# A cross-attention kernel: halved query projections, an earlier guard, a split residual and a reordered output

**Trace summary.** The page is one execution under the profiler, slowest core; times in us unless marked ns, Lnnn a source line. Parts: engine busy times, 40 slices in busy tenths (PEclk is TensorE's granted clock), DMA queues, the critical chain, the costliest instruction groups (busy, mean ns, idle before and its releaser), DMA issues.

```text
span 68.6 us, 1199 instructions; the slowest of 8 cores (67.5 to 68.6 us)
## 1 busy us (share of the span) xinstructions
PE 53.5 (78%) x384; PEld 24.5 (36%) x384; DVE 29.5 (43%) x78; ACT 36.4 (53%) x46; POOL 3.8 (6%) x11
## 2 busy tenths in 40 slices
PE   0999739988997698999999899898959999911000
PEld 0334127425343222535522212322419668800000
DVE  2000002069800550842488889883607028566000
ACT  2500040679779989985966996987950005040000
POOL 4400000000000000000000000000000006060000
PEclk9999999999999999999999999999999999999755
DMA  0797898100000000000000000000000000043000
GB/s 0 195 259 155 181 236 324 69 0 0 0 0 0 0 0 10 0 0 0 0 10 0 0 0 0 10 0 0 0 0 0 0 10 0 0 153 123 30 19 10
DMA packets 1721, 3.07 MB, mean 45 GB/s; under 512 B 176, under 2 KB 688, under 8 KB 1712
## 3 DMA queue, kind: packets, MB, share of 16 engines
q1 hardware_dynamic: 1712, 2.96, 16.1%
HBM read 2.43 MB, written 0.52 MB: 43 GB/s over the span
## 4 chain that ended last, share of the span: by engine, by line
PE 53%; ACT 14%; DMA 11%; issue 8%; POOL 1%; DVE 1%; SPq 1%; ACTq 0%; DVEq 0%; POOLq 0%
PE scores L276 18%; PE pv L293 16%; ACT probs L450 12%; DMA inputs<-packed 11%; PE scores L319 5%; PE pv L255 3%; PE scores L326 2%; PE scores L321 2%; PE scores L228 2%; PE pv L221 2%; PE pv L305 1%; POOL rstd L701 1%; PE pv L228 1%; SPq L193 1%; ACT k_rows L441 1%
## 5 line engine op out<-in xcount | busy, mean ns | idle before, releaser
L450 ACT ACTIVATE probs<-scores 128x1024 f32<-128x1024 f32 x32 | 31.0, 1024 | 6.2 <-PE scores L276 5.9
L293 PE MATMUL pv<-probs,v_ones 128*32 128x512 f32 (+1 forms) x160 | 16.2, 514 | 0.8 <-ACT probs L450 0.8
L276 PE MATMUL scores<-q_high,k_parts 32*128 32x512 f32 x48 | 6.1, 492 | 1.4 <-ACT probs L450 1.4
L293 PEld LDWEIGHTS pv<-probs,v_ones 128*32 128x32 f32 x160 | 4.0, 108 | 7.4 <-issue 6.4
L424 ACT ACTIVATE squares<-scores 128x257 f32<-128x257 f32 x4 | 1.5, 386 | 8.4 <-PE scores L326 8.4
L276 PEld LDWEIGHTS scores<-q_high,k_parts 32*128 32x128 f32 x48 | 2.4, 181 | 9.9 <-issue 9.9
L331 PE MATMUL pv<-warm 128*128 128x512 bf16 x10 | 4.4, 626 | 1.9 <-DVE warm L648 1.9
L558 DVE STREAM_TRANSPOSE turned<-pv 128x512 f32<-128x512 f32 (+1 forms) x5 | 3.0, 606 | 5.5 <-PE pv L293 5.5
L701 POOL TENSOR_TENSOR rstd<-var,minus_half 128x1 f32<-128x1 f32 x4 | 2.1, 548 | 57.0 <-ACT squares L424 57.0
L276 PE MATMUL scores<-q_rows,k_rows 16*128 16x512 f32 x32 | 4.6, 637 | 0.6 <-ACT probs L450 0.6
L276 PE MATMUL scores<-q_low,k_parts 16*128 16x512 f32 x48 | 5.0, 393 | 0.0
(11 more groups left out here) (61 smaller groups left out, 53.2 us busy)
## 6 DMA issues: line engine op xcount, KB each, us to landing
inputs<-packed SPq DMA_DIRECT2D x4, 256.0 KB, 7.9
inputs<-packed SPq DMA_DIRECT2D x1, 390.0 KB, 3.7
inputs<-packed SPq DMA_DIRECT2D x1, 384.0 KB, 6.1
inputs<-packed SPq DMA_DIRECT2D x1, 320.0 KB, 8.7
vectors<-vectors_in SPq DMA_DIRECT2D x1, 256.0 KB, 6.4
out<-result SPq DMA_DIRECT2D x1, 256.0 KB, 2.3
out<-result SPq DMA_DIRECT2D x2, 128.0 KB, 1.9
```

Of the source, the lines that this page charges most:

```text
L276: last = nc.tensor.matmul(score_bank(n, j), keys[:, kt * P:(kt + 1) * P], queries, start=i == 0, stop=i == terms - 1)
L293: last = nc.tensor.matmul(context_bank(g, q0, q1)[LANES * j:LANES * (j + 1)], v_ones[:, kt, GROUP * g + j, :], probs[:, n % PROBS, j, q0:q ...
L450: nc.scalar.activation(probs[:, n % PROBS, 2 * part:2 * part + 2, :], scores[:, s % SLOTS], ACT.Exp, scale=SCORE_SCALE).then_inc(probs_rea ...
```

**Timings so far.**

| what | us |
|---|---|
| median of 3 runs (lowest to highest) | 70.87 (70.75 to 70.97) |
| the profiled execution's own time | 71.41 |
| its span, slowest of 8 cores (range 67.5 to 68.6) | 68.6 |
| busy PE / weight loads / ACT / DVE / POOL | 53.5 / 24.5 / 36.4 / 29.5 / 3.8 |
| last exponential ends | 50.66 |
| last product of the output ends | 59.87 |
| last result written by VectorE | 62.23 |
| guard known | 63.68 |
| load of 390 KB / 384 KB / 256 KB x4 / 320 KB: issue to landing | 3.7 / 6.1 / 7.9 (median) / 8.7 |

**Reference program.**

```python
B, Sq, Skv, D_MODEL, N_HEADS, D_K = 8, 512, 512, 256, 16, 16
Q = (query @ Wq.T + bq).reshape(B, Sq, N_HEADS, D_K).transpose(0, 2, 1, 3)
K = (key_value @ Wk.T + bk).reshape(B, Skv, N_HEADS, D_K).transpose(0, 2, 1, 3)
V = (key_value @ Wv.T + bv).reshape(B, Skv, N_HEADS, D_K).transpose(0, 2, 1, 3)
scores = jnp.einsum('bhqd,bhkd->bhqk', Q, K) / np.sqrt(D_K)
attn = jax.nn.softmax(scores, axis=-1)
context = jnp.einsum('bhqk,bhkd->bhqd', attn, V).transpose(0, 2, 1, 3).reshape(B, Sq, D_MODEL)
output = context @ W_o.T + b_o
x = output + query
mu = jnp.mean(x, axis=-1, keepdims=True)
var = jnp.mean(jnp.square(x - mu), axis=-1, keepdims=True)
return (x - mu) / jnp.sqrt(var + LN_EPS) * ln_gamma + ln_beta
```

**Modification.**

- The loads are packed so that the queries come in halves. `w_q1` comes with the first load, and the second brings `w_k0` with the first half of the context. The second block's query projection moves from the loop ahead of it; `k0`'s second half moves behind `score(0)`. There are 6 warm-up products, not 10.
- The value bias is added where the values are copied, so the product of output weights and value bias goes.
- The guard no longer reads the sums. It takes the largest absolute value of each row of keys and queries, multiplies the two, sums over a head's 16 rows on TensorE, and compares the largest of those with a limit, in the middle of the loop. `attend(8)` waits for it.
- The residual is kept as a high and a low fp32r part, and so its product with the centring matrix becomes two fp32r products in place of one fp32 product.
- The last group's `attend` runs in halves within the loop, its last exponentials are taken by halves of queries over four banks, and the output products of all four tiles follow together.
- The fallback handles four query tiles at once; its loop has 16 passes, not 64.

The diff, without the fallback, the names and the host's packing:

```diff
-WARM_UP = 10
+WARM_UP = 6
...
-SUM_LIMIT = 2.0 ** 60
+BOUND_LIMIT = 0.98 * 64.0 / SCORE_SCALE
...
-PIECES = (("w_q0", D), ("columns", 12), ("x_0", S), ("x_1", S), ("w_k0", D), ("ctx_0", S), ("ctx_1", S),
-          ("w_v", C * D), ("w_k1", D), ("w_q1", D), ("w_o", C * D), ("ident", P))
-LOADS = (("w_q0", "x_0"), ("x_1", "w_k0"), ("ctx_0", "ctx_0"), ("ctx_1", "ctx_1"), ("w_v", "w_v"), ("w_k1", "w_q1"),
-         ("w_o", "ident"))
-VECTORS = ("gamma", "beta")
+PIECES = (("w_q0", D), ("w_q1", D), ("columns", 8), ("x_0", S), ("w_k0", D), ("ctx_0", S), ("x_1", S), ("ctx_1", S),
+          ("w_v", C * D), ("w_k1", D), ("w_o", C * D), ("ident", P), ("head_sum", HEADS // BLOCKS))
+LOADS = (("w_q0", "x_0"), ("w_k0", "ctx_0"), ("x_1", "x_1"), ("ctx_1", "ctx_1"), ("w_v", "w_k1"), ("w_o", "head_sum"))
+VECTORS = ("v_bias", "gamma", "beta")
-LOWER, V_BIAS, O_BIAS = 4, slice(5, 5 + C), slice(7, 7 + C)
...
+        x_high, x_low = sb("x_high", [P, 2, C, HALF], F32R), sb("x_low", [P, 2, C, HALF], F32R)
+        centre = sb("centre", [P, C, D], F32R)
...
-        q0_bank, k0_first_bank, k0_second_bank = scores[:, 2, 0, :], scores[:, 2, 1, 0:HALF], pv[:, 1, 0:HALF]
-        block1_bank = pv[:, 1, :]
+        q0_banks = scores[:, 2, 0, 0:HALF], scores[:, 2, 1, 0:HALF]
+        k0_banks = pv[:, 1, 0:HALF], pv[:, 1, HALF:S]
+        q1_bank, k1_bank = pv[:, 0, :], pv[:, 1, :]
...
-            for first, last in LOADS:
...
-            sp.dma_start(vectors[:], vectors_in.partition_broadcast(P)).then_inc(vectors_loaded, 16)
...
+            for first, last in LOADS[:5]:
+                load(first, last)
+            sp.dma_start(vectors[:, 0:1], vectors_in[0:1].partition_broadcast(P)).then_inc(v_bias_loaded, 16)
+            for first, last in LOADS[5:]:
+                load(first, last)
+            sp.dma_start(vectors[:, 1:], vectors_in[1:].partition_broadcast(P)).then_inc(vectors_loaded, 16)
...
+            def project(bank, w, source, half, done=None):
                 for c in range(C):
...
+                    last = nc.tensor.matmul(bank, w[:, c], source[half][:, c], start=c == 0, stop=c == C - 1)
+                if done is not None:
+                    last.then_inc(done, 1)
+
+            def project_q0(half):
+                pe.wait_ge(x_loaded[half], 16)
+                project(q0_banks[half], qk_w[Q0], xT, half, q_projected[half])
...
+            def project_q1(half):
+                pe.wait_ge(x_loaded[half], 16)
+                project(q1_bank[:, half * HALF:(half + 1) * HALF], qk_w[Q1], xT, half, q_projected[WHOLE] if half else None)
...
             def attend(n, half=None):
-                pe.wait_ge(probs_ready, 2 * n + 2)
+                pe.wait_ge(probs_ready, 2 * n + 1 + half if n == STEPS - 1 else 2 * n + 2)
-                    pe.wait_ge(bias_summed, 1)
+                    pe.wait_ge(v_ready, T)
+                elif n == 2 * T:
+                    pe.wait_ge(bound_found, 1)
...
-            def multiply_bias():
+            def find_bound():
+                pe.wait_ge(product_ready, 1)
                 pe.wait_ge(o_w_loaded, 16)
-                pe.wait_ge(v_ready, T)
...
+                pe.wait_ge(pv_copied, 1)
+                for b in range(BLOCKS):
+                    last = nc.tensor.matmul(pv[0:1, 0, b * 8:(b + 1) * 8], peak_product[:, b:b + 1], head_sum,
+                                            start=True, stop=True)
+                last.then_inc(bound_summed, 1)
             def output_first(run, t):
                 rows = slice(t * P, (t + 1) * P)
                 pe.wait_ge(y_begun, run * T + t + 1)
+                in_half = slice(t % 2 * P, (t % 2 + 1) * P)
                 for c in range(C):
-                    nc.tensor.matmul(y_bank[t], x_biased[:, c, rows], centre[:, c], start=c == 0, stop=False)
+                    for part in (x_high, x_low):
+                        nc.tensor.matmul(y_bank[t], part[:, t // 2, c, in_half], centre[:, c],
+                                         start=c == 0 and part is x_high, stop=False)
...
-            project_q(0)
+            project_q0(0)
+            project_q1(0)
             project_k0(0)
+            project_q0(1)
+            project_q1(1)
+            score(0)
             project_k0(1)
-            score(0)
+            score(1)
             project_v(0)
-            score(1)
+            score(2)
             project_v(1)
-            score(2)
-            project_k1(0)
             score(3)
-            project_k1(1)
+            project_k1()
             score(4)
-            project_q(1, (0,))
+            attend(0)
+            attend(1)
             score(5)
-            project_q(1, (1,))
+            project_v(2)
             score(6)
-            attend(0)
-            project_v(2)
+            project_v(3)
+            attend(2)
             score(7)
-            attend(1)
-            project_v(3)
...
+            attend(3)
+            score(8)
+            attend(4)
+            attend(5)
+            score(9)
+            attend(6)
+            find_bound()
+            score(10)
+            attend(7)
+            attend(8)
+            score(11)
+            attend(9)
+            score(12)
+            attend(10)
+            attend(11)
+            score(13)
+            attend(12, 0)
+            attend(12, 1)
+            score(14)
+            attend(13, 0)
+            attend(13, 1)
+            score(15)
+            attend(14, 0)
+            attend(14, 1)
+            attend(15, 0)
+            attend(15, 1)
+            pe.wait_ge(x_split, 1)
...
+            for t in range(T):
+                output_first(0, t)
+            for t in range(T):
+                output_last(0, t)
-            sum_sound()
...
-            act.wait_ge(q_projected[0], 1)
-            nc.scalar.activation(q_rows[:, 0], q0_bank, ACT.Identity, bias=qk_bias[:, Q0:Q0 + 1]).then_inc(q_biased[0], 1)
-            act.wait_ge(k_projected[K0_SECOND], 1)
-            nc.scalar.activation(k_rows[:, 0, HALF:S], k0_second_bank, ACT.Identity,
-                                 bias=qk_bias[:, K0:K0 + 1]).then_inc(k_biased[K0_SECOND], 1)
+            for half in range(2):
+                act.wait_ge(q_projected[half], 1)
+                nc.scalar.activation(q_rows[:, 0, half * HALF:(half + 1) * HALF], q0_banks[half], ACT.Identity,
+                                     bias=qk_bias[:, Q0:Q0 + 1]).then_inc(q_biased[half], 1)
-                if s == 8:
-                    act.wait_ge(k_projected[K1_WHOLE], 1)
-                    nc.scalar.activation(k_rows[:, 1], block1_bank, ACT.Identity,
-                                         bias=qk_bias[:, K1:K1 + 1]).then_inc(k_biased[K1_WHOLE], 1)
-                elif s == 12:
-                    act.wait_ge(q_projected[1], 1)
-                    nc.scalar.activation(q_rows[:, 1], block1_bank, ACT.Identity,
-                                         bias=qk_bias[:, Q1:Q1 + 1]).then_inc(q_biased[1], 1)
-                act.wait_ge(scores_ready, s + 1)
+                if s == 0:
+                    act.wait_ge(q_projected[WHOLE], 1)
+                    nc.scalar.activation(q_rows[:, 1], q1_bank, ACT.Identity,
+                                         bias=qk_bias[:, Q1:Q1 + 1]).then_inc(q_biased[WHOLE], 1)
+                elif s == 8:
+                    act.wait_ge(k_projected[WHOLE], 1)
+                    nc.scalar.activation(k_rows[:, 1], k1_bank, ACT.Identity,
+                                         bias=qk_bias[:, K1:K1 + 1]).then_inc(k_biased[WHOLE], 1)
-                nc.scalar.activation(probs[:, n % PROBS, 2 * part:2 * part + 2, :], scores[:, s % SLOTS], ACT.Exp,
-                                     scale=SCORE_SCALE).then_inc(probs_ready, 1)
+                if n < STEPS - 1:
+                    act.wait_ge(scores_ready, s + 1)
+                    to, of = probs[:, n % PROBS, 2 * part:2 * part + 2, :], scores[:, s % SLOTS]
+                else:
+                    act.wait_ge(scores_ready, 2 * STEPS)
+                    of = scores[:, 0:2, :, part * HALF:(part + 1) * HALF]
+                    to = probs[:, n % PROBS, :, part * HALF:(part + 1) * HALF].rearrange("p (a b) q -> p a b q", b=2)
+                nc.scalar.activation(to, of, ACT.Exp, scale=SCORE_SCALE).then_inc(probs_ready, 1)
...
-            def sum_bias():
-                dve.wait_ge(bias_multiplied, 1)
-                nc.vector.tensor_tensor(row_bias[:], block1_bank[:, 0:C], o_bias, ALU.add).then_inc(bias_summed, 1)
-            def bias_x():
-                dve.wait_ge(bias_summed, 1)
-                for c in range(C):
-                    last = nc.vector.tensor_scalar(x_biased[:, c], xT[c], row_bias[:, c:c + 1], None, ALU.add)
-                last.then_inc(x_ready, 1)
+                nc.vector.tensor_tensor(
+                    v_ones[:, t, :, 0:DK],
+                    pv[:, t // 2, t % 2 * D:(t % 2 + 1) * D].rearrange("p (h d) -> p h d", d=DK),
```

(191 more changed lines are left out.)

124 lines of the change are left out of this document (34 added, 90 removed).

**Predicted.** The prediction took four stretches to set the end: loads, a loop alternating TensorE and ScalarE, output products, and what follows the last result. Its terms, -0.5 + 2.4 - 3.3 + 0.3 - 0.8 = -1.9, gave 69.0 us, range 66.3 to 71.0.

**After the run.** The kernel now needs 2.2% more time.

The changed kernel takes 73.03 us (72.99 to 73.61) against 70.88 us: slower. The ratio is 1.022 with a 95% interval of 1.018 to 1.026.

What follows compares the result with a forecast made beforehand.

Steps and rivals of the forecast that it cites:

- the right stall: In the loop, VectorE's added work ahead of group 2's transposition puts it near 47.5 us, against 44.7 where TensorE wants it.
- The loop's term: First score to last exponential: VectorE's added work delays group 2's transposition, so the last exponential comes some 2.4 us later.
- The start's term: Before the first score: 1168 KB needed instead of 1286, about -0.5 us, less if fewer warm-up products slow the projections.
- The output's term: After the last exponential: about 6 us instead of 9.2 to the last product, -3.3; layer norm gives back 0.3.
- The guard's term: After the last result: flag no longer known 1.45 us late; with stores outstanding meanwhile, only about 0.8 us counts.
- The strongest way to slower: In the loop: VectorE's in-order stall grows to over 4.5 us, the earlier guard also holding up an attend; time 71.8 us.

**Why the prediction was wrong.**

The prediction said 69.0 us, faster; the kernel took 73.03 us against 70.88, slower. It had the right stall, and missed what a stall and a late landing do to TensorE's speed. On the slowest core its largest miss is the start, by 4.1 us, then the loop, by 2.7; the guard gained 1.9 more than it counted. Its sum also took 1168 KB for the loads ahead of the first score, which are 516, 384 and 256 KB, 1156 in all, a small slip.

**The main cause of the slowdown is the order of work on VectorE.** The centring matrix and the split of the residual, 3.7 us of work that nobody needs before the output, stood ahead of the transposition of group 2, for which TensorE waits in the middle of the loop. With these two calls moved behind that group's normalization, and nothing else changed, the kernel took 67.63 us (0.956 of before) instead of 72.3 to 72.5. The stretch from the first score to the last exponential fell from 43.60 to 38.98 us, where the kernel before has 38.85. The chain of waits that ends last runs through VectorE from 32 us on, so the guard's two maxima (2.3 us), which stand in that queue too, push the transposition back as well; no run moved them. The slow start alone, mended by ten warm-up products in the order of the change, took the kernel to 70.3 and 71.1 us, about the time before: with either cost gone it would not have been clearly slower, and the order is the larger one.

**The loop's term, +2.4 us for a later transposition of group 2, was 4.7 on the median core and 5.1 on the slowest.** The wait itself was foreseen rather well: TensorE's wait was put at 2.8 us (47.5 against 44.7) and was 3.2 us. The step that failed is what follows: the rest of the loop was priced at full speed. The trace shows a granted clock of 1.00 ahead of the wait and of 0.50 (1.2 GHz) in six microseconds behind it on the slowest core, in which TensorE was busy throughout; four score products took 0.80 us instead of 0.50. It went back to 0.98 only after that. On two other cores, with the same wait, the same six microseconds had 0.72, and their loop took 42.79 us instead of 43.96; with the wait gone the slowest core had 1.00 there. Against the loop without the wait (38.98 us) the wait of 3.2 us cost 3.8 to 5.0 us by core. The Trainium skill, page "TensorE: Matmul & The Clock Gate", section "The HAM clock gate", says that the array drops to 1.2 GHz after idling and returns to 2.4 GHz only after it has been kept busy; the trace agrees (1.00 ahead of the wait, 0.50 behind it, 0.98 from 58 us on). The same page, section "Architectural detail", calls VectorE's queue strictly first in, first out; the trace agrees: TensorE had finished group 2's context by 47.6 us, and the transposition started at 51.13 us, right behind the split.

**The start's term, -0.5 us, was +1.8 on the median core and +3.6 on the slowest.** The step that failed counted the kilobytes of all loads that the first score needs, and these did fall. But the first load grew from 390 to 516 KB and landed up to 2 us after the old one was first used, while the warm-up ended at 4.6 us instead of 6.3. On the slowest core TensorE idled for 3.2 us until 7.81 and then needed 2.04 us for four projection products and 3.41 us for eight more, where four of the same kind took 0.86 us a little later; it waited for no later load. The prediction named this only as "less if fewer warm-up products leave the projections slower". With the order mended, a load of its own for the second block's query weights and 10 warm-up products took 65.6 to 66.4 us (0.933 of before), and 18 warm-up products with the large load gave 66.27 in one execution, against 66.9 to 67.6 with the large load and 10 warm-up products. Ten warm-up products alone, in the order of the change, gained about 1.7 us; with the order mended they gained nothing that could be told (66.9 to 67.6 against 67.3 to 68.3). There the ten products had ended at 5.55 us on the slowest core, TensorE idled for 2.7 us, its first projections took the same 2.04 us, and the first score was at 14.3 us. Why the same ten products helped more in the order of the change, where the slowest first score was at 13.9 us, is not explained. The granted clock's column reads 1.00 in this stretch, so here only the durations of the products show the lower speed. The slowest of eight cores sets the time, and first scores spread over 4.6 us where they had spread over 0.9.

**The output's term, -3.0 us, was right:** from the last exponential to the last result 11.58 us became 8.55. How it came about was in part luck. A tile's residual had cost 1.06 us only for the first tile and 0.86 for the others; as four fp32r products it costs 0.66 and 0.47 to 0.49, which saves 1.5 us over the four tiles, where 1.06 for each would have given 2.3. The rest is the last group's second half: 1.86 us of its products had stood between the tiles, and are now done ahead of them.

**The guard's term, -0.8 us, was 2.6:** from the last result to the end 6.28 us became 3.69. The flag was known 1.45 us after the last result, and the step that failed took the stores for the cover of the guard's chain. With only the flag's comparison put back behind the last result that stretch was 5.14 us. From a late flag to the end 4.5 to 4.9 us passed before and 4.8 to 5.5 there, so with a late flag the end follows the flag and not the stores. So of the 2.6 us some 1.45 came back with the flag at the very end. The other 1.1 are left by subtraction; the chain that had made the old flag later still would explain them, but no run puts it back. What the engines do in those 5 us has no record here.

The strongest way to slower, a stall above 4.5 us and 71.8 us, is near the 72.3 to 72.5 us that came, but not by its mechanism: the stall was 3.2 us, and the rest came through the clock and the start rather than through the earlier guard. TensorE waited 1.2 us for the guard's bank, once, and that wait is still there in the kernel that takes 67.63 us.

**What to carry to other kernels.**

Work moved out of the tail has to go into a real gap of its engine: find, for each operation of an in-order queue, the next one behind it that another engine waits for, and put what nobody needs yet after that. Price a stall of TensorE at more than its length (here 3.2 us cost 3.8 to 5.0), since the clock that it loses is paid for in the products behind it. When a first load grows or a warm-up shrinks, look at the slowest core's first projection, not at the sum of kilobytes, and put a flag that all engines branch on well ahead of the end.

**What the hardware showed that was not expected.**

- Behind a wait of 3.2 us TensorE ran six busy microseconds at a granted clock of 0.50 on the slowest core; on two others it still had 1.00 when it resumed, and 0.72 over the same six.
- Between cores of one execution the first load of 516 KB let the projections start anywhere from 4.7 to 8.1 us, behind six warm-up products; with 388 KB and ten warm-up products the first ones ran at 5.5 to 6.1 us on all eight.
- With a flag raised beside the last result the span ended 5.1 us after that result (median of the cores), with one known in the loop 3.7 us after it.
